# K and Q laid out by transfers through a DRAM array instead of selection matmuls

**Profiler page.** The page is one execution under the profiler, slowest core; times in us unless marked ns, Lnnn a source line. Parts: engine busy times, 40 slices in busy tenths (PEclk is TensorE's granted clock), DMA queues, the critical chain, the costliest instruction groups (busy, mean ns, idle before and its releaser), DMA issues.

```text
span 456.5 us, 10663 instructions
## 1 busy us (share of the span) xinstructions
PE 358.5 (79%) x3629; PEld 257.3 (56%) x3629; DVE 253.0 (55%) x782; ACT 196.5 (43%) x453; POOL 282.1 (62%) x439
## 2 busy tenths in 40 slices
PE   2899999999799999999999999932039997876000
PEld 1566667667566676666666666622028876765000
DVE  8443475686457587477477478664502333333086
ACT  2334455454434654654654643412026554543061
POOL 7284445347644784885885856837705777777363
PEclk9999999999869999999999999965559999999555
DMA  4143737546725555444444434501147888872294
GB/s 95 33 108 88 187 95 186 131 105 157 192 66 147 134 133 146 111 111 111 112 108 111 124 102 118 153 9 27 41 127 230 237 255 230 232 224 64 73 245 113
DMA packets 57173, 60.16 MB, mean 132 GB/s; under 512 B 10992, under 2 KB 46452, under 8 KB 57120
## 3 DMA queue, kind: packets, MB, share of 16 engines
q1 hardware_dynamic: 47920, 50.19, 42.2%
q0 software_dynamic: 5120, 6.64, 4.8%
q10 hardware_dynamic: 4080, 2.66, 2.4%
HBM read 24.23 MB, written 25.63 MB: 109 GB/s over the span
## 4 chain that ended last, share of the span: by engine, by line
PE 54%; issue 12%; POOL 12%; DVE 10%; DMA 8%; ACT 1%; SPq 1%; POOLq 0%; DVEq 0%; ACTq 0%
PE ps L421 11%; PE ps L389 7%; POOL mixed L1212 6%; PE ps L471 5%; PE ps L393 5%; PE ps L406 4%; PE ps L403 4%; POOL routed L1164 4%; PE ps L400 4%; DMA mixed<-y_sb,y_idx 4%; DVE x_all L1034 3%; PE ps L472 2%; DMA k_blk<-k_rows 2%; PE ps L476 2%; PE ps L464 2%
## 5 line engine op out<-in xcount | busy, mean ns | idle before, releaser
L1135 POOL TENSOR_SCALAR_AFFINE_SELECT shift<-row_max 100x400 fp32r<-100x400 f32 x128 | 69.7, 545 | 88.3 <-DVE row_max L768 87.5
L768 DVE TENSOR_REDUCE row_max<-ps 100x4 f32<-100x400 f32 x128 | 73.0, 571 | 87.0 <-PE ps L393 84.0
L634 ACT ACTIVATE probs<-ps 100x400 f32<-100x400 f32 x128 | 64.5, 504 | 128.1 <-PE ps L406 128.1
L1212 POOL DMA_INDIRECT mixed<-y_sb,y_idx x64 | 62.4, 975 | 34.4 <-issue 16.9
L1164 POOL DMA_INDIRECT routed<-zrow,idx x64 | 66.6, 1041 | 16.3 <-issue 16.3
L393 PE MATMUL ps<-k_blk,q_rows 128*100 128x400 f32 x128 | 64.4, 503 | 3.7 <-DMA k_blk<-k_rows 3.7
L403 PE MATMUL ps<-q_blk,k_rows 128*100 128x400 f32 x128 | 63.7, 498 | 0.0
L421 PE MATMUL ps<-probs,v_blk 100*32 100x100 f32 x1024 | 48.9, 263 | 0.1
L389 PE MATMUL ps<-mask_ts,ident_bf 100*100 100x400 bf16 x128 | 48.8, 381 | 0.0
L421 PE MATMUL ps<-probs,den_mask 100*32 100x100 f32 x1024 | 45.8, 251 | 0.0
L406 PE MATMUL ps<-shift,neg_ones_r 100*100 100x400 f32 x128 | 45.1, 352 | 0.4 <-POOL shift L1135 0.4
(11 more groups left out here) (175 smaller groups left out, 674.8 us busy)
## 6 DMA issues: line engine op xcount, KB each, us to landing
routed<-blank SPq DMA_DIRECT2D x14, 812.5 KB, 6.0
pack_or_y<-packed SPq DMA_DIRECT2D x32, 321.0 KB, 3.2
k_blk<-k_rows SPq DMA_DIRECT2D x128, 50.0 KB, 2.0
q_blk<-q_rows SPq DMA_DIRECT2D x128, 50.0 KB, 2.0
zin<-routed SPq DMA_DIRECT2D x32, 130.0 KB, 2.6
routed<-blank SPq DMA_DIRECT2D x1, 1625.0 KB, 9.9
cs<-in_ctx SPq DMA_DIRECT2D x8, 200.0 KB
x_all<-in_x SPq DMA_DIRECT2D x8, 200.0 KB
```

What stands on the lines that cost most here:

```text
L634: nc.scalar.activation(probs[:, u % 4].rearrange("p j t -> p (j t)"), ps[0:T, BANK_ST + u % 2, 0:NT], ACT.Exp).then_inc(exped, 1)
L768: nc.vector.tensor_reduce(row_max[:, u % 2], ps[0:T, BANK_S + u % 2, 0:NT].rearrange("p (j s) -> p j s", j=HS), AX_X, ALU.max).then_inc(sc ...
L1135: pool.affine_select(out=shift[:, u % 4], in_=largest, compare_op=ALU.is_equal, fill=0.0, base=0, pattern=[[0, HS], [1, T]], channel_multi ...
L1212: pool.indirect_dma_start(mixed[:], bass.IndirectOffsetOnAxis(y_idx[:, i % 4, h:h + 1], 0), y_sb[:, i % 4, h], None, bounds_check=NOWHERE ...
```

**Timings so far.**

| | before |
|---|---|
| time, median of 3 (lowest to highest) | 459.01 us (456.28 to 463.61) |
| profiled execution: time, span | 458.3 us, 456.5 us |
| busy: PE, VectorE (DVE), ScalarE (ACT), GpSimd (POOL) | 79%, 55%, 43%, 62% |
| chain that ended last: PE, issue, POOL, DVE, DMA | 54%, 12%, 12%, 10%, 8% |
| of the chain, selection matmuls: L471, L472 | 5%, 2% |
| moved by DMA | 60.16 MB, mean 132 GB/s |

**Task.**

```python
q = (layernorm(x) @ Wq.T + bq); k = (ctx @ Wk.T + bk); v = (ctx @ Wv.T + bv)   # 16 heads of 8
scores = einsum('bhtd,bhsd->bhts', q, k) / sqrt(8) + causal
x = x + (einsum('bhts,bhsd->bhtd', softmax(scores), v) @ Wo.T + bo)
h = layernorm(x)                              # what the expert stage is given
z = layernorm(h) * ln_g + ln_b
w = top2(softmax(z @ rW + rb)), divided by their sum
x = x + h + sum over e of w_e * (gelu(z @ W1[e] + b1[e]) @ W2[e] + b2[e])
```

**Modification.** K and Q keep only one buffer of rounded part and remainder each. Once these are in SBUF, ScalarE's queue writes the rounded part and SyncE's queue the remainder to a DRAM array, in two of the four slots each, so that the array holds the rows in order; transfers then read the rows (`k_rows`, `q_rows`) and the diagonal blocks (`k_blk`, `q_blk`) from it. Sets 0 and 1 are placed one at a time in the group before, sets 2 and 3 together in unit 2 of their own group. The selection matrices, their 64 pairs of matmuls and ScalarE's 64 copies are gone, and so is the unused scan path. Blanks are no longer written over all regions ahead of time: after the counts of all groups but the last, 672 rows behind each expert's last row are written. Six of the eight scatters of the last group but one are issued before the last group's scales.

```diff
-    SLOTS = ((0, "cT"), (1, "K2"), (2, "k"), (3, "Q2"), (4, "pos"), (5, "xT"), (6, "K3"), (7, "q"),
-             (8, "O"), (9, "Q3"), (10, "K0"), (11, "Q0"), (12, "v"), (13, "zT"), (14, "K1"), (15, "Q1"), (15, "lg"))
-    START = ["cT", "k", "xT", "v", "K0", "q", "Q0", "K1", "Q1"]
+    SLOTS = ((0, "cT"), (2, "k"), (4, "pos"), (5, "xT"), (7, "q"), (8, "O"), (11, "v"), (13, "zT"), (15, "lg"))
+    START = ["cT", "k", "xT", "q", "v"]
...
+        k_set, q_set = (nc.dram_tensor(n, [2, HS, C, NT], F32).ap() for n in ("k_set", "q_set"))
...
+        def write_slots(eng, part, to, g, slots, written):
+            for s in slots:
+                eng.dma_start(to[g % 2].rearrange("n (j s d) t -> (n j) s d t", j=HS, s=4)[:, s], part[:].bitcast(F32)
+                              ).then_inc(written[g % 2], 16)
...
+            def write_rest(what, g):
+                sp.wait_ge(split_done, 2 * g + (1 if what == "k" else 2))
+                if what == "k":
+                    write_slots(sp, k_lo, k_set, g, (1, 3), k_written)
+                else:
+                    write_slots(sp, q_lo, q_set, g, (2, 3), q_written)
+
+            def place(what, g, first, last):
+                sets = slice(first, last)
+                if g > 0:
+                    sp.wait_ge(st_ready, (g - 1) * UNITS + BG * last)
+                else:
+                    for n in range(first, last):
+                        sp.wait_ge(blk_zeroed[n], 2)
+                if what == "k":
+                    sp.wait_ge(k_written[g % 2], WRITTEN * (g // 2 + 1))
+                else:
+                    sp.wait_ge(q_written[g % 2], WRITTEN * (g // 2 + 1))
+                src, rows_of, blk = (k_set, k_rows, k_blk) if what == "k" else (q_set, q_rows, q_blk)
+                rows_done, blocks_done = (st_placed, s_placed) if what == "k" else (s_placed, st_placed)
+                if what == "q":
+                    sp.dma_start(rows_of[:, sets].bitcast(F32), src[g % 2, sets].rearrange("n c t -> c n t")
+                                 ).then_inc(rows_done[first], 16)
                 for j in range(HS):
                     rows = slice(32 * j, 32 * j + 32)
-                    sp.dma_start(blk[rows, n, j].bitcast(F32), rows_of[rows, n].bitcast(F32)
-                                 ).then_inc(placed[n], 16)
+                    sp.dma_start(blk[rows, sets, j].bitcast(F32), src[g % 2, sets, rows].rearrange("n c t -> c n t")
+                                 ).then_inc(blocks_done[first], 16)
+                if what == "k":
+                    sp.dma_start(rows_of[:, sets].bitcast(F32), src[g % 2, sets].rearrange("n c t -> c n t")
+                                 ).then_inc(rows_done[first], 16)
+
+            def blank_after_ends():
+                sp.wait_ge(ends_ready, 1)
+                for e in range(NE):
+                    row = sp.value_load(ends[0:1, e:e + 1], min_val=0, max_val=NE * REGION - AHEAD)
+                    sp.dma_start(routed[bass.ds(row, AHEAD)].rearrange("(p f) c -> p (f c)", p=96), blank[0:96, :]
+                                 ).then_inc(blanks_written, 16)
...
+                    if u == 2:
+                        place("k", i, 2, 4)
+                        place("q", i, 2, 4)
+                    if u == 5 and i + 3 < G:
+                        load_group(sp, i + 3)
+                    if u == 4 and i + 1 < G:
+                        write_rest("k", i + 1)
+                    if u == 7 and i + 1 < G:
+                        place("k", i + 1, 0, 1)
+                        write_rest("q", i + 1)
+                    if u == 10 and i + 1 < G:
+                        place("k", i + 1, 1, 2)
+                        place("q", i + 1, 0, 1)
+                        place("q", i + 1, 1, 2)
...
                 if b == 0:
-                    pe.wait_ge(k_placed[n], g * PLACED + PLACED)
-                    pe.wait_ge(spare_emptied, emptied_by_act(use_of(f"Q{n}", g) + 1))
+                    pe.wait_ge(s_placed[min(n, 2)], g * PLACED + PLACED)
...
-                elif what[0] in "KQ":
-                    n = int(what[1])
-                    pe.wait_ge(split_done, g * 2 + (1 if what[0] == "K" else 2))
-                    hi, lo, m = (k_hi, k_lo, 2) if what[0] == "K" else (q_hi, q_lo, 0)
-                    rows = slice(32 * n, 32 * n + 32)
-                    nc.tensor.matmul(dst[:, 0:NT], sel[rows, m], hi[rows, par], start=True, stop=False)
-                    last = nc.tensor.matmul(dst[:, 0:NT], sel[rows, m + 1], lo[rows, par], start=False, stop=True)
...
-                elif what[0] == "K":
-                    n = int(what[1])
-                    last = nc.scalar.copy(k_rows[:, n], src[:, 0:NT])
-                elif what[0] == "Q":
-                    n = int(what[1])
-                    last = nc.scalar.copy(q_rows[:, n], src[:, 0:NT])
...
                 last.then_inc(spare_emptied, 1)
+                if what in ("k", "q"):
+                    act.wait_ge(spare_emptied, emptied_by_act(k + 1))
+                if what == "k":
+                    write_slots(act, k_hi, k_set, g, (0, 2), k_written)
+                if what == "q":
+                    write_slots(act, q_hi, q_set, g, (0, 1), q_written)
...
             second_of_two(G - 2)
-            for b in range(BG):
-                normalise(G - 1, b)
-            attended(G - 1)
-            second_stats(G - 1)
             read_places(G - 2)
             destinations(G - 2)
             count_taken(G - 2)
+            for b in range(BG):
+                normalise(G - 1, b)
+            dve.wait_ge(counted, 1)
+            nc.vector.tensor_tensor(ends[:], ps[0:T, BANK_COUNT, 0:NE], region_of[:], ALU.add).then_inc(ends_ready, 1)
+            attended(G - 1)
+            second_stats(G - 1)
...
-                    pool.wait_ge(blanks_written[g], 16 if g == 0 else 48 if g == G - 1 else 32)
+                    if g == G - 1:
+                        pool.wait_ge(blanks_written, 16 * (NE + 1))
...
             write_tokens(G - 1)
+            scatter(G - 2, 0, 6)
             scales_of_second(G - 1)
             residual_bias(G - 1)
-            scatter(G - 2, 0, 2 * BG)
+            scatter(G - 2, 6, 2 * BG)
             scatter(G - 1, 0, 2 * BG)
```

More of the change, by code:

```diff
@@ L30 @@
 MASKED = -1.0e37
-LOWEST = -3.0e38
 def wait(eng, sem, count):
@@ L75, in group_at @@
             return i - 2
-        return i if what in ("K2", "Q2", "K3", "Q3") else i + 1
+        return i + 1
     USES = [(what, 0) for what in START]
@@ L92, in used_at @@
         return [what for at, what in SLOTS if at == u and 0 <= group_at(what, i) < G]
-    PLACED = HS * 16
+    PLACED = (HS + 1) * 16
+    WRITTEN = HS * 16
     SLOT_TOKENS = 256
@@ L97, in xattn_moe_kernel @@
     MOST = -(-B * T // SLOT_TOKENS)
-    REGION = MOST * SLOT_TOKENS
+    AHEAD = 672
+    REGION = (G - 1) * NT + AHEAD
     ROW = C + 2
-    BLANK = 5 * ROW
+    BLANK = AHEAD // 96 * ROW
     NOWHERE = 8192
@@ L103, in xattn_moe_kernel @@
     PACK = HF + FC * C + FC + C
-    assert 2 * NT * G <= NOWHERE and NT % 5 == 0
+    assert 2 * NT * G <= NOWHERE and AHEAD % 96 == 0 and AHEAD >= NT + SLOT_TOKENS
     ctx = ExitStack()
@@ L146, in xattn_moe_kernel @@
         xn_t, c_t = sb("xn_t", [C, NT]), sb("c_t", [C, NT])
-        k_hi, k_lo = sb("k_hi", [C, 2, NT], F32R), sb("k_lo", [C, 2, NT], F32R)
-        q_hi, q_lo = sb("q_hi", [C, 2, NT], F32R), sb("q_lo", [C, 2, NT], F32R)
+        k_hi, k_lo, q_hi, q_lo = (sb(n, [C, NT], F32R) for n in ("k_hi", "k_lo", "q_hi", "q_lo"))
         k_rows, q_rows = sb("k_rows", [C, HS, NT], F32R), sb("q_rows", [C, HS, NT], F32R)
@@ L174, in xattn_moe_kernel @@
         blank = sb("blank", [C, BLANK])
+        ends = sb("ends", [T, NE], I32)
         taken = sb("taken", [T, NE])
@@ L201, in xattn_moe_kernel @@
         yin = [yin_a[:, g] for g in range(G // 2)] + [yin_b[:, g] for g in range(G // 2)]
-        routed = nc.dram_tensor("routed", [NE * REGION, ROW], F32).ap()
-        blank_rows = routed.rearrange("(e r) c -> e r c", e=NE)
+        routed = nc.dram_tensor("routed", [NE * REGION + SLOT_TOKENS, ROW], F32).ap()
+        k_set, q_set = (nc.dram_tensor(n, [2, HS, C, NT], F32).ap() for n in ("k_set", "q_set"))
         packed = nc.dram_tensor("packed", [NE * C, PACK], F32).ap()
@@ L214, in xattn_moe_kernel @@
         cs_loaded = [sem(f"cs_loaded{p}") for p in range(2)]
-        k_placed = [sem(f"k_placed{n}") for n in range(HS)]
-        q_placed = [sem(f"q_placed{n}") for n in range(HS)]
+        k_written = [sem(f"k_written{p}") for p in range(2)]
+        q_written = [sem(f"q_written{p}") for p in range(2)]
+        s_placed = [sem(f"s_placed{n}") for n in range(HS - 1)]
+        st_placed = [sem(f"st_placed{n}") for n in range(HS - 1)]
         wk_loaded, wq_loaded, wv_loaded, wo_loaded, late_loaded = (
@@ L221, in xattn_moe_kernel @@
             sem(n) for n in ("pool_step", "ident_built", "masks_built", "small_built"))
```

(104 more changed lines are left out.)

22 lines of the change are left out of this document (removed).

**Outcome.** New time over old: 0.9502, so faster.

The kernel after takes 437.12 us (median of 4 runs, 436.01 to 439.67), the kernel before beside it 459.82 us: a ratio of 0.9502 with a 95% interval of 0.946 to 0.9543, 22.7 us less. The profiled executions have spans of 434.1 and 456.5 us.

What follows compares the result with a forecast made beforehand. The prediction took TensorE to set the pace in the attention stage. From 459 us it took 35 (pairs) and 8 (late arrivals), added 6 (new waits), 5 (GpSimd) and 1.5 (start): 428.5, predicted 428, 80% range 411 to 446.

Steps and rivals of the forecast that it cites:

- TensorE's time for the selection matmuls: Attention stage: TensorE sets the pace, busy 73.19 of 74 us; removing 64 matmul pairs shortens the run.
- the late arrivals: Attention stage: waits for the earlier transfers' late blocks, one of 5.80 us, would go; 8 us gained over the run.
- 35 us for the pairs: Attention groups: 64 selection matmul pairs, each occupying TensorE about 0.55 us, would be saved; the page's chain says 32.
- 5 us that GpSimd would hold back: Half of the groups, where GpSimd scatters: it comes close to the pace, so 5 us of gain are lost.
- its 26 us per group: Attention groups: GpSimd's work taken as 26 us per group of about 34.
- four issues of 0.6 us each: Before the late block that held the chain 5.80 us: four transfer issues of about 0.6 us each.
- What it said on the clock: Stretch with the late block: TensorE's clock fell to 0.93 against 1.00.
- New waits: Attention groups: sets 2 and 3 fetched through DRAM with about 9 us to spare, tight; 6 us added.
- The start: Before the first scores: the write to DRAM and read back add 1 to 2 us.
- The end: After the last group: blanks after the counts and six scatters moved ahead change the time by about zero.
- The strongest way to the other side: Each group: late DRAM round trip, TensorE waits 4 us or more twice, lower clock; about 465 us; slower by over 2%: 0.03.

**Why the prediction was right in direction and put the gain a third too high.**

The forecast was 428 us, in a range of 411 to 446; measured were 437.1. It expected 31 us less and got 22.7.

- **Main cause: TensorE's time for the selection matmuls.** TensorE sets the pace of the attention groups, and a pair of these matmuls held it for 0.55 us. With 64 unread pairs put back into the kernel after, and nothing else of the old way, it took 457.1 us instead of 437.1, the time of the kernel before within the noise (ratio 0.9992, 0.9959 to 1.0025). That was the mechanism forecast. All else that the change did comes to nearly nothing, as the late arrivals that went stand against a later start and a longer first group.

- **Its size is the term that failed.** The sum took 35 us for the pairs less 5 us that GpSimd would hold back, so 30 net; 20 were measured. A unit (the work on one head set and one batch, 16 to a group) did shrink from 2.06 us with a pair to 1.51 without. With the pairs put back, group 2 grew by 4.3 us, all that eight pairs take, and groups 3 to 6 by 3.2 each. The 1.1 us missing in each of these four come to 4.5, close to the 5 forecast. What the forecast did not have is the first and the last group: they grew by 0.1 and 0.7 us, so that some 8 us of the pairs' time were worth nothing there. In the first group TensorE spent it waiting, above all for rows (busy 29.14 of 32.44 us, and 32.57 of 32.57 with the pairs back). In the last it was busy 24.44 of 27.06 us and waited for VectorE, in the longest case 1.76 us.

- **Why groups 4 to 6 stop at 30.9 us: VectorE and GpSimd became the next limit.** They have 23.5 and 24.6 us of work per group, and row maxima, diagonals, scatters and normalisation pass from one to the other. With two of TensorE's waiting pieces of work moved one unit later these groups still took 30.7 us, with a chain that held no TensorE piece; with 127 of 128 columns of GpSimd's addition left out besides they took 29.9, while groups 1 and 2, in which TensorE was busy all through, stayed at 28.9 and 29.1. The forecast named GpSimd alone, and its 26 us per group was misread: 52.39 us of work in a stretch of 74 us, which holds 2.16 groups, are 24.3 us per group.

- **The late arrivals (8 us expected) went, but for another reason than forecast.** The size was about right, 7.5 us in groups 2 and 3 (75.6 together, 68.1 in the kernel after with the pairs put back), by luck. They were put down to the transfers that the change replaces. With the copies of the expert weights alone moved to their new times, the kernel before took 451.6 us instead of 457.9 (ratio 0.9874, 0.9832 to 0.9916), and groups 2 and 3 lost their waits. With the new way of writing blanks and the new end alone the wait ahead of group 3 stayed, 1.78 us instead of 2.83, the one of 0.89 us ahead of group 2 went, and the time was 456.0. The change moved the copies too, which the forecast did not see. It also read four issues of 0.6 us each ahead of the late block, where the four took 5.59 us. What it said on the clock fits: in the kernel before, TensorE's clock went from 1.00 to 0.50 of the full one with the wait of 2.83 us at 120 us.

- **New waits (6 us expected): once, in the first group.** Every later group got its rows in time, so no wait shows there for the traffic of 75.4 MB instead of 60.2. In the first group TensorE idled 2.80 us for `q_rows` and then ran at 0.50 of the clock, 1.2 GHz, until about 49 us. Units 7 to 11 took 16.1 us there against 10.0 in the next group. These are the 6 us forecast, but at one place and not spread over the groups, which is luck. Zeroing the blocks earlier did not help: the DMA engines had no free time, at 280 GB/s, until the rows came.

- **The start (1 to 2 us expected) cost 4.4.** Of this some 2 us are no transfer at all. GpSimd's zeroing of two blocks fell on VectorE's four row operations, which took 4.43 us instead of 1.63; with the zeroing behind them they took 1.59 and the first scores began at 22.6 us instead of the 24.3 to 25.3 of the runs with the zeroing beside them. The Trainium skill ("SBUF — State Buffer", section "Who interferes with whom") says that VectorE's tensor_scalar can take a path to SBUF that it shares with GpSimd, and that the one who comes second is blocked for the whole instruction of the other; these runs agree, with 2.8 us lost beside two memsets of 1.43 us each. No loss shows beside GpSimd's selections of masks, 0.59 and 0.53 us, which overlap the 1.59 us.

- **The end (about zero expected) was zero:** 45.0 us before and 44.8 after from the last scores to the first expert matmul. The six earlier scatters did not pay: GpSimd then waited 6.52 us for the last group's indices, and that group's scatters began 29.7 us after the last scores, where it was 29.6. The expert stage took 121.6 us instead of 120.0; the cause stays open, and the change need not be it, as the stage took 121.2 us too with only the weights' copies moved.

- **The strongest way to the other side** (late rows in each group, lower clock, 465 us) happened in the first group alone, where one wait of 2.80 us was enough.

**What to carry to other kernels.**

Price the engine that is to be relieved by its time, but stop at the next engine's time in the same stretch, hand-overs included: here eight pairs of 0.55 us, 4.4 us, gave 3.2 in most groups and almost nothing in the first and the last. A change that moves other transfers along with its main part must be taken apart before a gain is put down to either; two late arrivals went with copies that only stood ahead in the queue. Give the first pass of a loop a forecast of its own, since its transfers all come at once: here it lost 2 us while the six groups behind it gained 3 to 8 each.

**What the runs showed of the hardware that had not been expected.**

- Two memsets of GpSimd's, 1.43 us each, cost VectorE 2.8 us over four row operations beside them (4.43 against 1.59 to 1.63 us). In the attention groups VectorE's multiply of 100 columns took 1.32 us instead of 0.27 beside GpSimd's addition of 1.28 us, and 0.26 when that addition was cut to one column.
- Four issues of 50 KB each on SyncE took 6.27 and 5.59 us right behind copies of weights within DRAM and 7.01 us behind the first writing of blanks, and 2.41 to 4.59 us elsewhere: the issuing queue itself slows down.
- One idle stretch of 2.80 us of TensorE was followed by about 8 us at a granted clock of 0.50, although TensorE was busy all through (8.00 of 8.00 us from 41 to 49). With the blanks and the end alone changed, an idle stretch of 1.78 us was followed by a fall to 0.50 as well (from 123 us on).
